# A sandwich layer on eight cores: transposes in two places, a shared last norm, and a down projection that opens with four columns together

## The chip, the cores and the metric

The program runs on the eight cores of one Trainium2 chip. Each core takes 1024 of the 8192 tokens with all the weights, and no core talks to another. The metric is device microseconds of the slowest core. The kernel before takes 4603.58 us (median of 3 runs, 4602.13 to 4604.21).

## The reference

One layer, with x of 2 x 4096 tokens by 4096 columns:

```
x = x + layernorm(attn(layernorm(x)))
x = x + layernorm(ffn(layernorm(x)))
attn: conv of width 3 (4096 -> 3 x 1024), heads, causal softmax in blocks of 128,
      output weights, projection 1024 -> 4096
ffn:  hidden = silu(x gate) * (x up), out = hidden down     (11008 hidden, rank-16 terms on each)
```

The parts that the change touches are the projection, the norm that feeds the ffn, the down product and the norm of its result.

## The kernel before

Every engine runs one program, written out by hand as Python loops; semaphores order the engines, and what stands in a program is issued in that order. A core has 8 blocks of 128 tokens for attention, and two halves t of 512 tokens for the ffn.

**Projection** (`pe_proj`). For each block b, TensorE computes eight pieces fb of 512 columns into six of the PSUM banks; ScalarE copies them out (`s_evac`); VectorE takes statistics, adds the residual into `xh`, and takes the statistics of that. ScalarE then normalizes the two halves h of the block into four tiles `tm` (`s_g_apply`). TensorE transposes the `tm` of block b-2 in four groups, all after piece fb = 1 of block b, through two banks (`BT[6]`, `BT[7]`); ScalarE copies each group into `xln2` (`s_g_copies`). Group 2 needs the bank of group 0, and group 3 that of group 1, to be copied out.

**Entry into the ffn** (`pe_up`, `v_act_sums`). After the last block come its transposes, a rank-16 product over `xln2` for each half (`pe_lora_a`), and, on VectorE, sums and differences of `xln2` (`sx`, and in place) for a product scheme that needs fewer multiplications. The gate and up products then run in two phases for 86 steps; phase 2 needs the sums `usb` of VectorE.

**Down** (`pe_down`). The hidden values lie in DRAM (`hid_d`) and are loaded for each half in groups of 8 chunks of 128 rows (`hid0g`, `hid1g`, 1 MB each). The weights come as pieces of 8 tiles (256 KB) through a ring of six buffers, `hring`, refilled by SyncE as TensorE frees one. A column dc is 128 output features, 11 pieces b; a half has 32 columns, each summed in bank dc % 2. Column 0 also forms the rank-16 product of the hidden chunks (the L555 matmuls), which needs every group for the first time. Each finished column goes ScalarE (`gsil`), TensorE (transposes), VectorE (`ffn`).

**Last norm.** For half 0, four row groups are normalized during the columns of half 1 (`J_DC`), each with a 2 MB load of the residual into one of two buffers `jx`, a shift on ScalarE, four quarters on VectorE, and a 2 MB store. For half 1 this comes after the last column; a load waits for the store out of the same buffer (`y_last_load`).

SyncE's queue carries, in the order written, nearly all loads, so a ring piece issued behind a 1 MB or 2 MB load follows it.

Of the kernel before, what the change touches and what calls it, by code (L numbers as in the profile page):

```python
# [23 lines left out]
NT = 2  # L24
# [68 lines left out]
def build_nc():  # L93
# [106 lines left out]
    jx = [carve(f"jx{i}", O_JX + i * 16384, [128, D], F32) for i in range(2)]  # L200
# [13 lines left out]
    def hch(t, k):  # L214
# [9 lines left out]
             "pjg ev f_bn f_ag f_va f_sd f_ri f_nm f_add g_bn g_ag g_va g_sd g_ri g_nm g_ap gt gtc "  # L224
# [16 lines left out]
    JX = [es.enter_context(nc.semaphore(f"sem_jx{i}")) for i in range(2)]  # L241
    OS = [es.enter_context(nc.semaphore(f"sem_o{i}")) for i in range(2)]
# [279 lines left out]
    def pe_up(pe):  # L522
        pe_lora_a(pe, 0)
        pe_g_transposes(pe, NB - 1)
        pe_lora_a(pe, 1)
        for u in range(NU):
            pe_phase1(pe, u, 0)
            if u == 0:
                pe.wait_ge(S["xc"], 1)
                pe.wait_ge(S["gtc"], 32)  # L530
                pe.matmul(PX[:, :], band[0:64, 4 * WP:4 * WP + 128], xy[0:64, :],
                          start=True, stop=True).then_inc(S["xs"], 1)
            pe_phase1(pe, u, 1)
            for i in range(4):
                pe_phase2(pe, u, i)

    def pe_down(pe, t):
        c0 = t * N_DN
        for dc in range(DC):
            n = t * DC + dc  # L540
            if n == 0:
                pe.wait_ge(S["r5"], NU)
                pe.wait_ge(S["r2"], NU)
                pe.wait_ge(S["mb"], NU)
            elif n >= 2:
                pe.wait_ge(S["dns"], n - 1)
            for b in range(11):
                ks = range(8 * b, min(8 * b + 8, MCH))
                if dc == 0:
                    for k in ks:  # L550
                        g = group_of(t, k)
                        if k == ks[0] or k == h_groups[t][g][0]:
                            pe.wait_ge(HT[g], 16 if t == 0 or g == 11 else 32)
                        j = k % 4
                        m = pe.matmul(B[2][32 * j:32 * j + RK, :], lora[:, 1024 + k * RK:1024 + (k + 1) * RK], hch(t, k),  # L555
                                      start=(k < 4), stop=(k >= MCH - 4), tile_position=(0, 32 * j))
                    if b == 10:
                        m.then_inc(S["xd"], 1)
                ch = c0 + dc * 11 + b
                w = hring[ch % H_SLOTS]  # L560
                pe.wait_ge(HS[ch % H_SLOTS], 16 * (ch // H_SLOTS + 1))
                for ti, k in enumerate(ks):
                    i = pe.matmul(B[dc % 2][:, :], w[:, ti * 128:(ti + 1) * 128], hch(t, k),  # L563
                                  start=(k == 0), stop=False)
                if b == 10:
                    if dc == 0:
                        pe.wait_ge(S["xdc"], 4 * (t + 1))
                    i = pe.matmul(B[dc % 2][:, :], w[:, 768:896], xabuf[:, :], start=False, stop=True)  # L568
                i.then_inc(S["hring"], 1)
                if b == 1 and dc > 0:  # L570
                    pe_down_transposes(pe, n - 1)
        pe_down_transposes(pe, t * DC + DC - 1)
# [256 lines left out]
    def v_proj(ve):  # L829
        for b in range(NB + 1):  # L830
            if b == NB:
                ve.wait_ge(S["gtc"], 16)
                ve.wait_ge(S["pjg"], NB * 8)
                v_sx5(ve, 0)
                v_sx5(ve, 1)
# [122 lines left out]
    def v_down(ve, t):  # L958
        ve.wait_ge(S["xd"], t + 1)
        for j in range(4):  # L960
            ve.tensor_copy(xabuf[32 * j:32 * j + RK, :], B[2][32 * j:32 * j + RK, :]).then_inc(S["xdc"], 1)
# [104 lines left out]
    def s_proj(sc):  # L1066
        for b in range(NB + 1):
            if b >= 2:
                if b == 6:

                    sc.wait_ge(X2[3], 32)
                s_g_copies(sc, b - 2)
            if b < NB:
                for fb in range(6):
                    s_evac(sc, b, fb)
            if b > 0:
                s_sqrt(sc, "g", b - 1, st2[(b - 1) % 2])
            if b < NB:
                s_evac(sc, b, 6)
            if b > 0:  # L1080
                s_g_apply(sc, b - 1, 0)
            if b < NB:
                s_evac(sc, b, 7)
                s_sqrt(sc, "f", b, st[b % 2])
            if b > 0:
                s_g_apply(sc, b - 1, 1)

# [26 lines left out]
    def s_up(sc):  # L1114
        s_g_copies(sc, NB - 1)
# [20 lines left out]
    def s_down(sc, t):  # L1136
        for dc in range(DC):
            n = t * DC + dc
            sc.wait_ge(S["hring"], t * N_DN + (dc + 1) * 11)
            if n >= 2:  # L1140
                sc.wait_ge(S["dnt"], n - 1)
            sc.copy(gsil[:, (dc % 2) * 512:(dc % 2 + 1) * 512], B[dc % 2][:, :]).then_inc(S["dns"], 1)  # L1142
            if t == 1:
# [3 lines left out]
                if dc - 1 in J_DC:  # L1147
                    s_last_store(sc, 0, J_DC.index(dc - 1))
# [4 lines left out]
    def scalar_prog(sc):  # L1153
# [15 lines left out]
        for g in range(4):  # L1169
            for h in range(2):  # L1170
                s_last_shift(sc, 1, g, h)
            if g > 0:
                s_last_store(sc, 1, g - 1)
        s_last_store(sc, 1, 3)
# [48 lines left out]
    def y_hring(sy, n):  # L1223
        if n >= H_SLOTS:
            sy.wait_ge(S["hring"], n - H_SLOTS + 1)
        dc, b = n // 11 % DC, n % 11
# [3 lines left out]
    def sync_prog(sy):  # L1230
# [46 lines left out]
        sy.wait_ge(S["g_ap"], 16)  # L1277
# [11 lines left out]
        y_hring(sy, 0)  # L1289
        y_hring(sy, 1)  # L1290
        for g in range(1, 6):
            y_hidden(sy, 0, g)
            if g < 5:
                y_hring(sy, g + 1)
        sy.wait_ge(S["c2"], 4 * NU)
        for g in range(6, HGRP - 1):
            y_hidden(sy, 0, g)
        for n in range(6, NT * N_DN):
            y_hring(sy, n)
            if n < N_DN and n % 33 == 32 and n // 33 < 9:  # L1300
# [4 lines left out]
            if n == N_DN + H_SLOTS - 1:  # L1305

                for g in range(9, 12):
                    y_hidden(sy, 1, g)
# [7 lines left out]
        y_last_load(sy, 6)  # L1316
        y_last_load(sy, 7)
        sy.wait_ge(OS[0], 64)
        sy.wait_ge(OS[1], 64)

    def y_last_load(sy, m):
        if m >= 2:
            sy.wait_ge(OS[m % 2], 16 * (m // 2))
        sy.dma_start(jx[m % 2][:, :], x2_d[m * 128:(m + 1) * 128, :]).then_inc(JX[m % 2], 16)
# [160 lines left out]
```

## Time and profile before

| | |
|---|---|
| median of 3 runs | 4603.58 us |
| profiled execution, its own time | 4602.23 us |
| its span on the slowest core (core 2) | 4600.7 us |
| PE busy | 4411.4 us (96%), 21157 instructions |
| DVE, ACT busy | 1834.5 us (40%), 550.0 us (12%) |
| chain that ended last, share of PE | 91% |
| chain, share of DMA | 4% |

The span is read from the first to the last instruction of a core, in microseconds from its start. In the timeline, a row is a run of equal instructions: start, length, engine, line, output and inputs, count, and in brackets how long the engine had been idle and what ended that. The projection lies at 942 to 1110 us of core 2, the entry into the ffn at 1110 to 1160, the gate and up products until 3266, the first half of down until 3904, the second until 4542, and the last norm of the second half from there to the end.

### The profile page before, as it was taken

To read this page: it belongs to the slowest core of one execution; us is meant where nothing else is said; L and a number is where in the kernel's file an instruction comes from. 1 tells how busy PE (TensorE), PEld (TensorE's weight loads), DVE (VectorE), ACT (ScalarE), POOL (GpSimd) and SP (SyncE) were. 2 spreads that over 40 slices of the span, in tenths; PEclk is the share of its full clock that TensorE was granted. 3 is DMA by queue.
4 is the path that set the end of the run, shared out by engine and by line. 5 is a ranking of instruction groups with operands and counts; after the bars stand their busy time and mean duration, and the time that the engine had idled before them with its cause. 6 is when DMAs were issued, how large, how long until landed. Compare 5 with 4: busy or idle time off the path is not lost.

```text
span 4600.7 us, 57439 instructions; the slowest of 8 cores (4564.7 to 4600.7 us)
## 1 busy us (share of the span) xinstructions
PE 4411.4 (96%) x21157; PEld 1992.7 (43%) x21157; DVE 1834.5 (40%) x3456; ACT 550.0 (12%) x1021; POOL 4.2 (0%) x11
## 2 busy tenths in 40 slices
PE   5999999898999999999999999999899999999994
PEld 3444444433444444444444444444344444344442
DVE  7444444657555555555555555555200000001002
ACT  7000000545010010010010010010000000000001
POOL 0000000000000000000000000000000000000000
PEclk8999999988999999999999999999999999999997
DMA  6444445145444444444444444444655555676654
GB/s 195 115 116 114 114 116 179 38 153 184 130 144 134 144 144 134 144 144 134 144 143 135 144 142 136 144 141 137 201 169 169 167 168 159 181 217 185 183 150 172
DMA packets 256475, 685.80 MB, mean 149 GB/s; under 512 B 25542, under 2 KB 33862, under 8 KB 244166
## 3 DMA queue, kind: packets, MB, share of 16 engines
q1 hardware_dynamic: 242780, 641.29, 46.7%
q10 hardware_dynamic: 13424, 40.85, 2.3%
q8 instruction: 176, 2.88, 0.2%
q14 instruction: 95, 0.78, 0.1%
HBM read 625.94 MB, written 56.10 MB: 148 GB/s over the span
## 4 chain that ended last, share of the span: by engine, by line
PE 91%; DMA 4%; ACT 2%; DVE 2%; issue 1%; DVEq 0%; SPq 0%; POOLq 0%; ACTq 0%
PE bank L511 26%; PE bank L563 24%; PE bank L304 14%; PE bank L485 7%; PE bank L496 6%; PE bank L490 6%; DMA hring<-dn_s 3%; PE bank L454 2%; PE bank L324 1%; PE bank L388 1%; PE bank L518 1%; PE bank L280 1%; ACT tm L1062 0%; DMA xw<-xs 0%; PE bank L348 0%
## 5 line engine op out<-in xcount | busy, mean ns | idle before, releaser
L511 PE MATMUL bank<-xln,usb 128*128 128x512 bf16 x5504 | 1202.0, 379 | 1.7 <-DVE usb L897 1.7
L511 PEld LDWEIGHTS bank<-xln,usb 128*128 128x128 bf16 x5504 | 538.5, 98 | 651.4 <-issue 2.2
L563 PE MATMUL bank<-hid1g,hring 128*128 128x512 bf16 x2752 | 609.9, 380 | 16.0 <-DMA hring<-dn_s 16.0
L563 PE MATMUL bank<-hid0g,hring 128*128 128x512 bf16 x2752 | 609.2, 380 | 11.7 <-DMA hring<-dn_s 11.7
L965 DVE COPY ffn<-bank 128x512 bf16<-128x512 bf16 x64 | 27.2, 425 | 1120.8 <-PE bank L583 1120.8
L563 PEld LDWEIGHTS bank<-hid1g,hring 128*128 128x128 bf16 x2752 | 266.8, 98 | 339.3 <-issue 27.9
L563 PEld LDWEIGHTS bank<-hid0g,hring 128*128 128x128 bf16 x2752 | 267.7, 98 | 333.6 <-issue 20.4
L304 PE MATMUL bank<-vt,raw 128*128 128x512 bf16 x1536 | 362.8, 379 | 1.7 <-DVE vt L625 1.7
L304 PE MATMUL bank<-vt,gsum 128*128 128x512 bf16 x1536 | 362.8, 379 | 0.0
L895 DVE TENSOR_TENSOR usb<-rawb 128x512 bf16<-128x512 bf16 x344 | 145.5, 423 | 465.6 <-DMA rawb<-gu_s 280.8
L485 PE MATMUL bank<-sx,rawa 128*128 128x512 bf16 x1376 | 326.0, 380 | 0.0
L490 PE MATMUL bank<-sx,rawa 128*128 128x512 bf16 x1376 | 325.1, 379 | 0.0
L496 PE MATMUL bank<-sx,usa 128*128 128x512 bf16 x1376 | 325.1, 379 | 0.0
L896 DVE TENSOR_TENSOR usb<-rawb 128x1024 bf16<-128x1024 bf16 x344 | 234.9, 683 | 0.0
L304 PEld LDWEIGHTS bank<-vt,raw 128*128 128x128 bf16 x1536 | 150.2, 98 | 183.0 <-issue 2.0
L304 PEld LDWEIGHTS bank<-vt,gsum 128*128 128x128 bf16 x1536 | 150.3, 98 | 181.2
L906 DVE TENSOR_TENSOR wbuf<-bank,rfive 128x512 f32<-128x512 f32 x86 | 59.5, 691 | 369.9 <-PE bank L496 369.9
L649 DVE TENSOR_TENSOR gsum<-raw 128x512 bf16<-128x512 bf16 x192 | 81.2, 423 | 310.7 <-PE bank L304 268.0
L490 PEld LDWEIGHTS bank<-sx,rawa 128*128 128x128 bf16 x1376 | 134.6, 98 | 162.3
L496 PEld LDWEIGHTS bank<-sx,usa 128*128 128x128 bf16 x1376 | 134.6, 98 | 162.4
L485 PEld LDWEIGHTS bank<-sx,rawa 128*128 128x128 bf16 x1376 | 127.5, 98 | 161.8 <-issue 19.9
L1142 ACT CAST gsil<-bank 128x512 bf16<-128x512 f32 x64 | 37.4, 585 | 1233.0 <-PE bank L568 1233.0
(131 smaller groups left out, 2720.1 us busy)
## 6 DMA issues: line engine op xcount, KB each, us to landing
hring<-dn_s SPq DMA_DIRECT2D x640, 256.0 KB, 2.8
rawb<-gu_s SPq DMA_DIRECT2D x258, 512.0 KB, 3.6
rawa<-gu_s SPq DMA_DIRECT2D x172, 512.0 KB, 5.8
raw<-conv_s SPq DMA_DIRECT2D x192, 384.0 KB, 3.2
rawb<-gu_s SPq DMA_DIRECT2D x86, 544.0 KB, 5.2
hid_d<-hstage ACTq DMA_DIRECT2D x43, 512.0 KB, 2.7
xw<-xs SPq DMA_DIRECT2D x18, 1024.0 KB, 7.8
xh<-xs SPq DMA_DIRECT2D x16, 1024.0 KB, 7.9
```

Source lines behind the costliest of these rows:

```text
L280: i = pe.matmul(bank[:, q * 4 * WP:q * 4 * WP + 4 * n], xb[w % 2][0:rows, dc * 128:(dc + 1) * 128], band[0:rows, 0:4 * WP].rearrange("p (i ...
L304: i = pe.matmul(bank[m][:, :], src[:, d, :], vt[:, m, dc, :], start=(dc == 0), stop=(dc == DC - 1))
L454: i = pe.matmul(B[e % 6][:, :], amix[b // 4][:, kc, (b % 4) * 128:(b % 4 + 1) * 128], pj[:, fb, kc, :], start=False, stop=(kc == 7))
L485: m = pe.matmul(M5[:, :], w[:, k // 4, 1, (k % 4) * 128:(k % 4 + 1) * 128], sx5[:, 8 * i + k, :], start=(i == 0 and k == 0), stop=(i == 1 ...
L490: m = pe.matmul(M2[:, :], w[:, k // 4, 0, (k % 4) * 128:(k % 4 + 1) * 128], sx2[:, 8 * i + k, :], start=(i == 0 and k == 0), stop=(i == 1 ...
L496: m = pe.matmul(M1[:, :], us1[n % U1_SLOTS][:, k // 4, (k % 4) * 128:(k % 4 + 1) * 128], sx1[:, 8 * i + k, :], start=(i == 0 and k == 0), ...
L511: m = pe.matmul(bank[:, :], u2(n, quad)[:, k * 128:(k + 1) * 128], rhs[:, 4 * i + k, :], start=(i == 0 and k == 0), stop=False)
L563: i = pe.matmul(B[dc % 2][:, :], w[:, ti * 128:(ti + 1) * 128], hch(t, k), start=(k == 0), stop=False)
L649: ve.tensor_tensor(u[:, 1, :], w3[:, 0, :], w3[:, 1, :], op=ALU.add).then_inc(S["gs_u"], 1)
L895: ve.tensor_tensor(u2(n, 3), w2(n, 3), w2(n, 0), op=ALU.add).then_inc(S["s2"], 1)
L896: ve.tensor_tensor(u[:, 0:1024], w[:, 1024:2048], w[:, 0:1024], op=ALU.subtract).then_inc(S["s2"], 1)
L906: ve.tensor_tensor(w[:, :], M1[:, :], r5[u % 2][:, :], op=ALU.subtract).then_inc(S["ma"], 1)
```

## The change

Five edits. (1) In the projection the transposes of block b-2 go to two places, groups 0 and 1 after piece 1, groups 2 and 3 after piece 4, and so do ScalarE's copies. (2) For the last block, ScalarE normalizes one half and VectorE the other, and the four copies alternate between them; VectorE's first sums move behind the norm. (3) In half 0 of down the first four columns run together, piece by piece, in four banks; their results are transposed during column 4. (4) Hidden groups are loaded among ring pieces. (5) The last norm has four residual buffers: the loads for row groups 6 and 7 are issued during the columns of half 1, and stores go out in halves of 1 MB. To make room, `O_H1B`, `O_FFN1` and `O_JX` move.

```diff
-    def pe_g_transposes(pe, b):
-        for grp in range(4):
+    def pe_g_transposes(pe, b, grps):
+        for grp in grps:
             n = b * 4 + grp
-            pe.wait_ge(S["g_ap"], b * 2 + grp // 2 + 1)
+            if b == NB - 1 and grp >= 2:
+                pe.wait_ge(S["g_av"], grp - 1)
+            else:
+                pe.wait_ge(S["g_ap"], b * 2 + grp // 2 + 1)
...
                 if fb == 1 and b >= 2:
-                    pe_g_transposes(pe, b - 2)
-        pe_g_transposes(pe, NB - 2)
+                    pe_g_transposes(pe, b - 2, (0, 1))
+                if fb == 4 and b >= 2:
+                    pe_g_transposes(pe, b - 2, (2, 3))
+        pe_g_transposes(pe, NB - 2, range(4))
...
+    def down_order(t):
+        lead = 4 if t == 0 else 0
+        return ([(dc, b) for b in range(11) for dc in range(lead)]
+                + [(dc, b) for dc in range(lead, DC) for b in range(11)])
...
     def v_act_sums(ve):
+        b = NB - 1
+        s, x = st2[b % 2], xh(2 * b + 1)
+        ve.wait_ge(S["g_nm"], b + 1)
+        ve.wait_ge(S["gt"], 4 * b)
+        for q in range(2):
+            ve.tensor_scalar(tm[2 + q][:, :], x[:, q * 1024:(q + 1) * 1024], s[:, 52:53], s[:, 53:54],
+                             op0=ALU.mult, op1=ALU.add).then_inc(S["g_av"], 1)
+        ve.wait_ge(S["gtc"], 16)
+        ve.wait_ge(S["pjg"], NB * 8)
+        v_sx5(ve, 0)
+        v_sx5(ve, 1)
+        ve.wait_ge(S["gtc"], 4 * NB - 3)
+        g_copy(ve, ve.tensor_copy, NB - 1, 1)
         v_sx5(ve, 2)
+        ve.wait_ge(S["gtc"], 4 * NB - 1)
+        g_copy(ve, ve.tensor_copy, NB - 1, 3)
         v_sx5(ve, 3)
...
-    def s_g_copies(sc, b):
+    def g_copy(eng, copy, b, grp):
         t, off = b // 4, (b % 4) * 128
-        for grp in range(4):
-            sc.wait_ge(S["gt"], b * 4 + grp + 1)
-            sc.copy(xln2[t][:, grp * 8:(grp + 1) * 8, off:off + 128],
-                    BT[6 + grp % 2].rearrange("p (c t) -> p c t", t=128)).then_inc(S["gtc"], 1)
+        eng.wait_ge(S["gt"], b * 4 + grp + 1)
+        copy(xln2[t][:, grp * 8:(grp + 1) * 8, off:off + 128],
+             BT[6 + grp % 2].rearrange("p (c t) -> p c t", t=128)).then_inc(S["gtc"], 1)
...
-        y_hring(sy, 0)
-        y_hring(sy, 1)
-        for g in range(1, 6):
+        for n in range(4):
+            y_hring(sy, n)
+        y_hidden(sy, 0, 1)
+        y_hring(sy, 4)
+        y_hring(sy, 5)
+        for g in range(2, 6):
             y_hidden(sy, 0, g)
-            if g < 5:
-                y_hring(sy, g + 1)
         sy.wait_ge(S["c2"], 4 * NU)
-        for g in range(6, HGRP - 1):
-            y_hidden(sy, 0, g)
         for n in range(6, NT * N_DN):
             y_hring(sy, n)
+            if n in (7, 11, 15, 19):
+                y_hidden(sy, 0, 6 + (n - 7) // 4)
...
+            if n == J_LOADS[3] + 33:
+                y_last_load(sy, 6)
+                y_last_load(sy, 7)
...
     def y_last_load(sy, m):
-        if m >= 2:
-            sy.wait_ge(OS[m % 2], 16 * (m // 2))
+        if 2 <= m < 6:
+            sy.wait_ge(OS[m % 2], 32 * (m // 2))
+        elif m == 6:
+            sy.wait_ge(S["j_res"], 16)
```

ScalarE's program for one block of the projection before: L1050 copies transposed groups into `xln`, L1044 empties the pieces, L990 is a square root, L1062 the norm.

```order
L1050 COPY xln_90<-bank 128x8x128 x4
L1044 COPY attn<-bank 128x512 x6
L990 ACTIVATE st<-st 128x1
L1044 COPY attn<-bank 128x512
L1062 ACTIVATE tm_88<-xh_82,st 128x1024
```

And now, with the lines of the changed file (L1089 copies groups, L1084 empties pieces, L1030 the root, L1105 the norm):

```order
L1089 COPY xln_90<-bank 128x8x128 x2
L1084 COPY attn<-bank 128x512 x4
L1089 COPY xln_90<-bank 128x8x128 x2
L1084 COPY attn<-bank 128x512 x2
L1030 ACTIVATE st<-st 128x1
L1084 COPY attn<-bank 128x512
```

Two of the four copies have moved behind the fourth piece; the number of instructions is the same.

SyncE's queue at the start of down before: from the sixth ring piece (`hring_126`) over hidden groups 5 to 9 (the groups are `hid0g_132` to `hid0g_141`) to the seventh piece, the first that reuses a buffer (`hring_121`):

```order
L1228 DMA hring_126<-dn_s 128x1024
L1221 DMA hid0g_137<-hid_d 128x4096
L1221 DMA hid0g_138<-hid_d 128x4096
L1221 DMA hid0g_139<-hid_d 128x4096
L1221 DMA hid0g_140<-hid_d 128x4096
L1221 DMA hid0g_141<-hid_d 128x4096
L1228 DMA hring_121<-dn_s 128x1024
```

And now, where the groups are `hid0g_134` to `hid0g_143`:

```order
L1279 DMA hring_126<-dn_s 128x1024
L1272 DMA hid0g_136<-hid_d 128x4096
L1272 DMA hid0g_137<-hid_d 128x4096
L1272 DMA hid0g_138<-hid_d 128x4096
L1272 DMA hid0g_139<-hid_d 128x4096
L1279 DMA hring_121<-dn_s 128x1024
L1279 DMA hring_122<-dn_s 128x1024
L1272 DMA hid0g_140<-hid_d 128x4096
L1279 DMA hring_123<-dn_s 128x1024
```

The seventh ring piece stood behind ten groups and stands behind six; a group now follows every four pieces.

The last two residual loads in SyncE's queue before, at the end of the program:

```order
L1228 DMA hring_126<-dn_s 128x1024
L1228 DMA hring_121<-dn_s 128x1024
L1228 DMA hring_122<-dn_s 128x896
L1324 DMA jx_130<-x_d 128x4096
L1324 DMA jx_131<-x_d 128x4096
```

And now, in column 22 of half 1:

```order
L1279 DMA hring_126<-dn_s 128x896
L1279 DMA hring_121<-dn_s 128x1024
L1380 DMA jx_132<-x_d 128x4096
L1380 DMA jx_133<-x_d 128x4096
L1279 DMA hring_122<-dn_s 128x1024
```

The pair has moved ahead of the last 109 ring pieces, into two buffers of its own.

## Rows read from the trace of the kernel before

**Rows 1.** Cores: span, mean granted clock.

```profile
core 0: 4588.8 us, clock 0.981
...
core 2: 4600.7 us, clock 0.976
```

**Rows 2.** Windows of core 2: busy times, granted clock, DMA share, GB/s.

```profile
940.00:1090.00 150.00, 143.98 (x669) 59.74 (x667) 100.78 (x163) 76.83 (x111) 0.00 (x0) 0.81 0.52 183
1165.00:3240.00 2075.00, 2075.00 (x9783) 925.75 (x9782) 1073.29 (x2025) 201.13 (x336) 0.00 (x0) 1.00 0.46 141
```

**Rows 3.** A window of core 3, in the projection.

```profile
1000.00:1060.00 60.00, 57.14 (x290) 24.94 (x288) 45.08 (x72) 36.43 (x50) 0.00 (x0) 0.81 0.61 204
```

**Rows 4.** Waits of PE, 975 to 1100 us: total, times, longest.

```profile
PE bank L432 <- ACT xln L1050: 6.3, 12, 1.3
```

**Rows 5.** Timeline of PE, two pieces of the projection.

```profile
988.28 4.37 PE L454 MATMUL bank<-pj,amix 128*128 128x512 bf16 x16
```

**Rows 6.** Timeline of PE, entry into the ffn.

```profile
1130.38 1.05 PE L432 MATMUL bank<-id_b,tm 128*128 128x128 bf16 x16 [2.74 <-ACT tm L1062]
...
1138.04 9.40 PE L468 MATMUL bank<-xln,lora 128*32 128x512 bf16 x32 [1.25 <-ACT xln L1050]
...
1160.05 5.12 PE L511 MATMUL bank<-xln,usb 128*128 128x512 bf16 x23 [1.72 <-DVE usb L897]
```

**Rows 7.** Timelines of DVE and ACT, entry into the ffn.

```profile
1114.23 2.36 DVE L799 TENSOR_TENSOR sx<-xln 128x2048 bf16<-128x2048 bf16 x2 [0.24 <-DVE st L793]
...
1127.76 4.64 ACT L1062 ACTIVATE tm<-xh,st 128x1024 bf16<-128x1024 f32 x4 [0.73 <-DVE st L610]
```

**Rows 8.** Groups by form, DVE and ACT: busy us, mean ns, idle before.

```profile
L778 DVE SCALAR_TENSOR_TENSOR xh<-attn,st,xh 128x2048 f32<-128x2048 f32 x16 | 36.9, 2348 | 1.2 <-DVE st L793 1.2
...
L732 DVE COPY spt<-bank 128x1024 bf16<-128x1024 bf16 x16 | 11.0, 686 | 14.6 <-PE bank L359 14.6
...
L1050 ACT COPY xln<-bank 128x1024 bf16<-128x1024 bf16 x32 | 30.6, 1008 | 0.7 <-PE bank L432 0.7
```

**Rows 9.** Timeline of PE, first column of down.

```profile
3265.84 0.61 PE L555 MATMUL bank<-hid0g,lora 128*16 128x512 bf16 x8
3266.38 1.90 PE L563 MATMUL bank<-hid0g,hring 128*128 128x512 bf16 x8
...
3281.92 0.61 PE L555 MATMUL bank<-hid0g,lora 128*16 128x512 bf16 x8 [2.50 <-DMA hid0g<-hid_d]
...
3313.35 0.38 PE L568 MATMUL bank<-xabuf,hring 128*128 128x512 bf16 x1 [1.70 <-DVE xabuf L961]
```

**Rows 10.** Window of core 2, start of down.

```profile
3254.00:3282.00 28.00, 23.91 (x142) 9.32 (x144) 7.44 (x13) 0.00 (x0) 0.00 (x0) 1.00 0.97 312
```

**Rows 11.** Timeline of PE, three columns of half 1 of down.

```profile
3935.31 0.39 PE L583 MATMUL bank<-id_b,gsil 128*128 128x128 bf16 x4
...
3960.20 3.57 PE L563 MATMUL bank<-hid1g,hring 128*128 128x512 bf16 x8 [7.45 <-DMA hring<-dn_s]
3963.57 0.63 PE L583 MATMUL bank<-id_b,gsil 128*128 128x128 bf16 x4
...
3983.58 0.39 PE L583 MATMUL bank<-id_b,gsil 128*128 128x128 bf16 x4
...
4002.58 0.39 PE L583 MATMUL bank<-id_b,gsil 128*128 128x128 bf16 x4
```

**Rows 12.** Timelines of ACT and DVE, last norm.

```profile
4548.97 7.68 ACT L1094 ACTIVATE jx<-jx,st 128x2048 f32<-128x2048 f32 x4 [1.64 <-DVE st L871]
...
4571.16 2.00 ACT L1094 ACTIVATE jx<-jx,st 128x2048 f32<-128x2048 f32 x1 [14.51 <-DMA jx<-x_d]
...
4551.07 9.65 DVE L878 SCALAR_TENSOR_TENSOR jx<-ffn,st,jx 128x1024 f32<-128x1024 bf16 x8 [1.90 <-ACT jx L1094]
```

**Rows 13.** Windows of core 2, last norm.

```profile
4556.00:4560.00 4.00, 0.00 (x0) 0.00 (x0) 4.00 (x4) 0.65 (x1) 0.00 (x0) 0.50 0.85 356
...
4572.00:4576.00 4.00, 0.00 (x0) 0.00 (x0) 2.74 (x3) 3.05 (x2) 0.00 (x0) 0.50 1.09 459
```

More of the change, by code:

```diff
@@ L199, in build_nc, with jbuf @@
     ffn = [carve(f"ffn{t}", o, [128, 4 * D], BF16) for t, o in enumerate((O_FFN0, O_FFN1))]
-    jx = [carve(f"jx{i}", O_JX + i * 16384, [128, D], F32) for i in range(2)]
+    jx = [carve(f"jx{i}", o, [128, D], F32) for i, o in enumerate(O_JX)]
+    def jbuf(n):
+        return n % 2 if n < 4 else n - 4
     h_groups = [[(8 * g, min(8, MCH - 8 * g), O_H0 - 8192 * (g + 1) if g < 10 else O_H0 - MCH * 1024)
@@ L240, in build_nc, with j_loads @@
     HS = [es.enter_context(nc.semaphore(f"sem_h{i}")) for i in range(H_SLOTS)]
-    JX = [es.enter_context(nc.semaphore(f"sem_jx{i}")) for i in range(2)]
-    OS = [es.enter_context(nc.semaphore(f"sem_o{i}")) for i in range(2)]
+    JX = [es.enter_context(nc.semaphore(f"sem_jx{i}")) for i in range(4)]
+    OS = [es.enter_context(nc.semaphore(f"sem_o{i}")) for i in range(4)]
+    def j_loads(n):
+        return n // 2 + 1 if n < 4 else 3 if n < 6 else 1
     N_DN = DC * 11
@@ L535, in pe_up, with d_bank, d_end @@
                 pe_phase2(pe, u, i)
+    def down_order(t):
+        lead = 4 if t == 0 else 0
+        return ([(dc, b) for b in range(11) for dc in range(lead)]
+                + [(dc, b) for dc in range(lead, DC) for b in range(11)])
+    d_order = [(t, dc, b) for t in range(NT) for dc, b in down_order(t)]
+    def d_bank(n):
+        return B[n] if n < 4 else B[n % 2]
+    def d_end(n):
+        return d_order.index((n // DC, n % DC, 10)) + 1
     def pe_down(pe, t):
-        c0 = t * N_DN
@@ L539, in pe_down @@
-        for dc in range(DC):
+        for ch in range(t * N_DN, (t + 1) * N_DN):
+            _, dc, b = d_order[ch]
             n = t * DC + dc
[L541 to L548, printed above, removed]
-                if dc == 0:
[L550 to L571, printed above, removed]
@@ new lines, in pe_down @@
+            ks = range(8 * b, min(8 * b + 8, MCH))
+            if b == 0:
+                if n == 0:
+                    pe.wait_ge(S["r5"], NU)
+                    pe.wait_ge(S["r2"], NU)
+                    pe.wait_ge(S["mb"], NU)
+                elif n == 3:
+                    pe.wait_ge(S["f2"], NU)
+                elif n >= 4:
+                    pe.wait_ge(S["dns"], n - 3 if n < 6 else n - 1)
+            if dc == 0:
+                for k in ks:
+                    g = group_of(t, k)
+                    if k == ks[0] or k == h_groups[t][g][0]:
+                        pe.wait_ge(HT[g], 16 if t == 0 or g == 11 else 32)
+                    j = k % 4
+                    m = pe.matmul(B[7 - 5 * t][32 * j:32 * j + RK, :], lora[:, 1024 + k * RK:1024 + (k + 1) * RK], hch(t, k),
+                                  start=(k < 4), stop=(k >= MCH - 4), tile_position=(0, 32 * j))
+                if b == 10:
+                    m.then_inc(S["xd"], 1)
@@ new lines, in pe_down @@
+            w = hring[ch % H_SLOTS]
+            pe.wait_ge(HS[ch % H_SLOTS], 16 * (ch // H_SLOTS + 1))
+            for ti, k in enumerate(ks):
+                i = pe.matmul(d_bank(n)[:, :], w[:, ti * 128:(ti + 1) * 128], hch(t, k),
+                              start=(k == 0), stop=False)
+            if b == 10:
+                if dc == 0:
+                    pe.wait_ge(S["xdc"], 4 * (t + 1))
+                i = pe.matmul(d_bank(n)[:, :], w[:, 768:896], xabuf[:, :], start=False, stop=True)
@@ L572, in pe_down @@
+            i.then_inc(S["hring"], 1)
+            if n == 4 and b % 2 == 1 and b < 8:
+                pe_down_transposes(pe, b // 2)
+            elif n > 4 and b == 1 and dc > 0:
+                pe_down_transposes(pe, n - 1)
         pe_down_transposes(pe, t * DC + DC - 1)
@@ L960, in v_down @@
         for j in range(4):
-            ve.tensor_copy(xabuf[32 * j:32 * j + RK, :], B[2][32 * j:32 * j + RK, :]).then_inc(S["xdc"], 1)
+            ve.tensor_copy(xabuf[32 * j:32 * j + RK, :], B[7 - 5 * t][32 * j:32 * j + RK, :]).then_inc(S["xdc"], 1)
         for dc in range(DC):
@@ L1066, in s_proj @@
     def s_proj(sc):
-        for b in range(NB + 1):
+        for b in range(NB):
             if b >= 2:
@@ L1071, in s_proj @@
                     sc.wait_ge(X2[3], 32)
[L1072 to L1075, printed above, removed]
+                s_g_copies(sc, b - 2, (0, 1))
+            for fb in range(4):
+                s_evac(sc, b, fb)
+            if b >= 2:
+                s_g_copies(sc, b - 2, (2, 3))
+            for fb in range(4, 6):
+                s_evac(sc, b, fb)
             if b > 0:
                 s_sqrt(sc, "g", b - 1, st2[(b - 1) % 2])
-            if b < NB:
-                s_evac(sc, b, 6)
+            s_evac(sc, b, 6)
             if b > 0:
                 s_g_apply(sc, b - 1, 0)
-            if b < NB:
-                s_evac(sc, b, 7)
-                s_sqrt(sc, "f", b, st[b % 2])
+            s_evac(sc, b, 7)
+            s_sqrt(sc, "f", b, st[b % 2])
             if b > 0:
                 s_g_apply(sc, b - 1, 1)
+        s_g_copies(sc, NB - 2, range(4))
+        s_sqrt(sc, "g", NB - 1, st2[(NB - 1) % 2])
+        s_g_apply(sc, NB - 1, 0)
     def s_last_shift(sc, t, g, h):
@@ L1114, in s_up @@
     def s_up(sc):
-        s_g_copies(sc, NB - 1)
+        g_copy(sc, sc.copy, NB - 1, 0)
+        sc.wait_ge(S["gtc"], 4 * NB - 2)
+        g_copy(sc, sc.copy, NB - 1, 2)
         sc.wait_ge(S["f_add"], 16)
@@ L1147, in s_down @@
                 if dc - 1 in J_DC:
-                    s_last_store(sc, 0, J_DC.index(dc - 1))
+                    for h in range(2):
+                        s_last_store(sc, 0, J_DC.index(dc - 1), h)
         sc.preload_act_table(AF.Sqrt)
@@ L1168, in scalar_prog @@
             s_down(sc, t)
[L1169 to L1174, printed above, removed]
+        for k in range(8 + 2):
+            if k < 8:
+                s_last_shift(sc, 1, k // 2, k % 2)
+            if k >= 2:
+                s_last_store(sc, 1, (k - 2) // 2, k % 2)
     def y_raw(sy, n):
@@ L1304, in sync_prog @@
                 y_hidden(sy, 1, n // 33)
-            if n == N_DN + H_SLOTS - 1:
-                for g in range(9, 12):
-                    y_hidden(sy, 1, g)
+            if n in (N_DN - 3, N_DN, N_DN + 3):
+                y_hidden(sy, 1, 9 + (n - N_DN + 3) // 3)
             if n == N_DN + 22:
```

50 lines of the change are left out of this document (23 added, 27 removed).

## The prediction

> **What bounds the kernel now.** The page comes first: TensorE is busy 96% of the span and makes up 91% of the chain of waits, so only stretches in which TensorE waits, or has ended, can be won; the change removes no matmul. The view of the cores [rows 1] says which core to read: core 2 sets the time, 11.9 us behind core 0. The windows show where it falls behind [rows 2, 3]: in the projection cores 2 and 3 had a granted clock of 0.81, between the two levels of 0.50 (1.2 GHz) and 1.00 (2.4 GHz), and core 2 had 1.00 in the gate and up products. So the sum is made on core 2. Then the waits of TensorE by stage, and the timelines at the places that the edits touch: short waits for ScalarE's copies in the projection [rows 4], a chain over ScalarE and VectorE at the entry into the ffn [rows 6, 7], a first column of down that waits for loads [rows 9], and a last norm in which a load follows a store [rows 12]. The rest is not edited.
>
> **Transposes in two places.** Twelve waits for the copy of a bank, 6.3 us in all [rows 4]. They arise because group 2 is transposed right after group 1, while ScalarE has still to empty the bank of group 0. Now three pieces lie between, 2.2 us each (two take 4.37 us, [rows 5]), against two copies of 1.0 us [rows 8]. No instruction is added. Queued behind the moved copies is the emptying of pieces 4 and 5, which comes 2 us later for it; TensorE wants those banks only in the next block. I take 6.3 us. Bounds: 0, if ScalarE fell behind and the wait moved to the banks of the pieces, and 6.3.
>
> **The shared last norm.** Two things start earlier. The residual of the last block no longer stands behind two sums of 2.36 us together [rows 7], so the norm starts at 1125.4 instead of 1127.76. And ScalarE does half of the 4.64 us; the first transposes, at 1130.38 before [rows 6], come at about 1128.1. VectorE's half is two tensor_scalar on 1024 elements, an operation that the trace does not show; the nearest form takes 2348 ns for 2048 elements [rows 8], so 1.17 us each, done by 1127.8. The copies then alternate, 1.0 us on ScalarE and 0.69 on VectorE [rows 8], each waiting for the one before: with transposes and semaphores about 5.4 us, so the second rank-16 product starts at 1133.5 instead of 1138.04. But now VectorE is late: behind its last copy, at 1133.2, stand sums of some 10.6 us, so phase 1 starts at 1143.9 and not at 1142.9, when the product ends; before, the product ended at 1147.4. The differences and the first `usb`, 12.4 us more on VectorE, gated phase 2 before [rows 6] and gate it again, at 1156.3 against 1160.05. The term is 3.7 us. Bounds: 0, if the moved sums cost what the copies give, and 5.5.
>
> **Four columns together.** Before, column 0 ended at 3313.57, 47.7 us after its start at 3265.84 [rows 9], and three more columns of 19.0 us (3983.58 to 4002.58, [rows 11]) end at 3370.6. With no wait but the 1.70 us for `xabuf`, the four would take 10 x 0.54 + 0.41 us for the rank-16 rows (3265.84 to 3266.38, [rows 9]), 4 x 18.8 for the pieces, and that wait: 82.7 us, until 3348.5, so at most 22 us are to be won. What is left is the queue. Group 5 let TensorE go at 3281.92 [rows 9], and twelve transfers were in by then; the same twelve are ahead of the seventh piece now, in another order. TensorE has work for 2 x 0.54 + 6 x 1.73 us, until 3277.3, and waits until 3282.8: 5.5 us. At 312 GB/s [rows 10], less what the last hidden store and group 10 take through ScalarE's queue, I estimate 270 for this one: 0.9 us a piece, 3.9 a group. Piece 8, behind pieces 6 and 7 and a group, lands at 3288.5, where TensorE would come at 3286.8: 1.7 us. Piece 12 lands as TensorE comes for it, and from there a group and four pieces (2.1 MB) take 6.7 to 7.8 us against 7.5 of matmuls. The clock falls in the first wait (matmuls of 446 ns stood behind one of 7.45 us, [rows 11]), but slow matmuls then fill part of the second; I allow 1.5 us. 22 - 5.5 - 1.7 - 1.5 gives 13 us. Bounds: 0, if loads bind throughout, and 22. The emptying and transposing of columns 0 to 3 is about 1 us each, beside the 18.8 us of column 4.
>
> **Loads for row groups 6 and 7.** This part costs. The two loads of 2 MB stand ahead of a ring piece that TensorE wants five pieces, 8.7 us, later. The same pair at the same place of a column is in the trace: loads 0 and 1, behind ring piece 22 of half 1. TensorE waited 7.45 us, and two columns took 28.26 and 20.01 us instead of 19.0 [rows 11]: 10.3 us. That pair stays; the new one adds as much. Bounds: 6 and 14. Groups 9 to 11 of half 1, now at three places, cost nothing: each delays a piece by some 3.5 us of the 8.7.
>
> **The last norm.** Before, ScalarE waited 14.51 us for a load behind a store [rows 12], and once more for the next. Now all four residuals are there. ScalarE's eight shifts take 15.4 us (four are 7.68) and VectorE's sixteen quarters at 1.206 us (eight are 9.65) end at 4570.4 [rows 12]; the first store goes at 4554.7, after the third shift. The 8.39 MB take 23.6 us at 356 GB/s and 18.3 at 459 [rows 13]. With 2 us to land, the stores end at 4580.3 at the lower rate; at the higher, VectorE and the last 1 MB decide, 4575.5. I take the lower, since that window holds a store alone: 20.4 us less than 4600.7. Bounds: 8, at half of 459, and 25.
> The Trainium skill's page "DMA: Bandwidth & Descriptors" (section Bandwidth) gives each core about 358 GB/s while both cores of a memory domain stream, and more to a core alone. By that figure the stores end at 4580 and the 25 is out of reach; the window at 356 agrees with it, the one at 459, where a load ran beside a store, does not.
>
> **The sum.** 6.3 + 3.7 + 13 - 10.3 + 20.4 = 33.1 us less. The profiled execution took 4602.2 (a span of 4600.7 and 1.5 around it), so 4569.1; the median of the runs shown is 1.4 above it: 4570.5.
>
> **The rivals.** (B) The loads bind the start of down throughout, since four columns ask for four times the pieces in the same time, and the term is 0: 4583.5. For it: a DMA share of 0.97 there [rows 10]. Against it: once the groups are in, about at piece 20, 1 MB of pieces for 7.5 us of matmuls is 140 GB/s. (C) Cores 2 and 3 are not held at 0.81 this time, and a core like core 0 sets the end, 11.9 us lower [rows 1]: 4558. Nothing in the change speaks for it but that the waits, and so the load, are others. (D) Eight cores store at once and each gets half of 459 GB/s: the stores last 36.5 us, 13 more than in the sum: 4583.5. Against it: the stores of before fell together on several cores too. (E) Slower: the 0.81 outlasts the projection, because TensorE no longer pauses in it. The place is the start of the gate and up products; the price is 273 ns a matmul (4.37 us for 16, [rows 5]) instead of 216 (18.8 for 87), a fifth of the stretch, so the 33.1 us are gone once it lasts 160 us longer, and at 300 us the time is 4633. Against it: the gate and up products kept TensorE full at 1.00 [rows 2].
> The Trainium skill's page "TensorE: Matmul & The Clock Gate" (section "Seeing it yourself") describes a peak-current limiter that holds the clock of a whole die at 13/16 while dense matmuls last on it. By it the gate and up products should run at that clock before and after, and a denser projection could only lower it on more cores. This trace agrees with the ratio, 0.81, and not with the rest: 1.00 in the denser stage [rows 2].
>
> **How the numbers follow.** Forecast 0.62, B 0.15, C 0.10, D 0.07, E 0.06. The likeliest is 4570.5. With its bounds not all at one end it reaches from 4560 to 4583; C and the better ends go down to 4553, B and D with a dearer pair of loads up to 4589, and outside lie E and the corners of the others. About 0.2% (9 us) is what a measurement can tell from no change. Faster by more than that are the first four cases but for 0.02 of B and D: 0.92. Of E 0.02 is within it and 0.04 slower: 0.04 and 0.04.
>
> **What would show it.** In the changed profile: no waits for `xln` in blocks 2 to 7; phase 2 of the first step still waiting for VectorE, and 10 us earlier; in the first four columns two waits for ring pieces of together 7 us, and none after the sixth group; in column 22 of half 1 a wait of 7 us with a low clock behind it; at the end no load, and stores one behind the other until 38 us after the last transposes. It would be wrong with waits for ring pieces all through the first four columns, with more than 14 us lost in column 22, or with another core than 2 or 3 at the end.

## The result, and the profile after

The changed kernel takes 4550.15 us (median of three undisturbed runs, 4547.54 to 4550.64; 4550.4 with the disturbed fourth) against 4602.85 for the kernel before: ratio 0.9886, 95% interval 0.9867 to 0.9906. That is faster, as forecast, but 20 us below the forecast of 4570.5 and some 3 us below the range. (In some executions of most kernels half of the chip ran slower; the others are the undisturbed ones, and the medians below are theirs.)

The starts of instructions in the timelines give an account by stage, on the core that sets the end:

| stage (us) | before, core 2 | after, core 3 | difference | forecast |
|---|---|---|---|---|
| until the projection starts | 942.83 | 940.95 | -1.9 | 0 |
| projection | 167.10 | 134.63 | **-32.5** | -6.3 |
| to the first rank-16 product | 8.95 | 8.95 | 0 | 0 |
| from there to phase 2 | 41.17 | 36.72 | -4.5 | -3.7 |
| gate and up products | 2105.79 | 2105.80 | 0 | 0 |
| down, first four columns | 104.89 | 95.13 | -9.8 | -13, with the next |
| down, fifth column | 19.00 | 19.67 | +0.7 | |
| down, the rest to the last transposes | 1152.35 | 1169.33 | +17.0 | +10.3 |
| last norm and stores | 58.62 | 37.42 | -21.2 | -20.4 |
| span | 4600.7 | 4548.6 | -52.1 | -33.1 |

The cores of the changed kernel (span, mean granted clock). Cores 2 and 3 are no longer apart from the others in clock, which answers to [rows 1]:

```profile
core 0: 4522.3 us, clock 0.987
core 1: 4534.9 us, clock 0.985
core 2: 4548.2 us, clock 0.985
core 3: 4548.6 us, clock 0.985
```

Windows of core 3 after (stretch, its length, busy times and counts of PE, PEld, DVE, ACT and POOL, granted clock, DMA share, GB/s), in the projection and in the gate and up products, to set beside [rows 2, 3]: the first now shows 1.00 where 0.81 stood.

```profile
960.00:1060.00 100.00, 100.00 (x584) 46.42 (x584) 93.08 (x152) 70.41 (x101) 0.00 (x0) 1.00 0.63 232
1125.00:3220.00 2095.00, 2095.00 (x9878) 934.62 (x9877) 1082.61 (x2041) 205.11 (x342) 0.00 (x0) 1.00 0.46 140
```

The timeline of PE after, core 3, one block of the projection (start, length, engine, line, operation, count): transposes (L444) stand at two places and no bracket, that is no wait, stands behind them; sixteen matmuls take 3.63 us where [rows 5] had 4.37. From one pair of transposes to the same of the next block it is 17.31 us.

```profile
989.29 3.63 PE L466 MATMUL bank<-pj,amix 128*128 128x512 bf16 x16
992.76 1.06 PE L444 MATMUL bank<-id_b,tm 128*128 128x128 bf16 x16
...
999.69 1.06 PE L444 MATMUL bank<-id_b,tm 128*128 128x128 bf16 x16
...
1010.07 1.06 PE L444 MATMUL bank<-id_b,tm 128*128 128x128 bf16 x16
```

The entry into the ffn after, PE on core 3, for [rows 6]. Between the second rank-16 product (L482) and phase 2 (L525), phase 1 waits 0.22 us for a sum, phase 2 1.43 us for `usb`.

```profile
1084.53 8.49 PE L482 MATMUL bank<-xln,lora 128*32 128x512 bf16 x32
...
1098.80 9.86 PE L482 MATMUL bank<-xln,lora 128*32 128x512 bf16 x32 [1.41 <-DVE xln L1089]
1108.87 1.89 PE L499 MATMUL bank<-sx,rawa 128*128 128x512 bf16 x8 [0.22 <-DVE sx L835]
...
1121.25 7.07 PE L525 MATMUL bank<-xln,usb 128*128 128x512 bf16 x32 [1.43 <-DVE usb L937]
```

The first four columns of down after, for [rows 9]. Two waits for ring pieces, the first at the seventh piece, with slow matmuls behind it (6.51 us for 16, where 3.63 is the other rows' time; the granted clock from 3245 to 3249 us was 0.50); then none.

```profile
3235.14 3.63 PE L592 MATMUL bank<-hid0g,hring 128*128 128x512 bf16 x16
3245.56 6.51 PE L592 MATMUL bank<-hid0g,hring 128*128 128x512 bf16 x16 [6.80 <-DMA hring<-dn_s]
...
3253.71 7.07 PE L592 MATMUL bank<-hid0g,hring 128*128 128x512 bf16 x32 [1.10 <-DMA hring<-dn_s]
...
3321.80 0.38 PE L597 MATMUL bank<-xabuf,hring 128*128 128x512 bf16 x1
```

Half 1 of down after, for [rows 11]: the wait of loads 0 and 1, and now one like it for loads 6 and 7, in column 22. From the transposes in column 22 back to those of the column before it is 28.90 us instead of 19.0, so 9.9 us are lost there.

```profile
3913.27 3.57 PE L592 MATMUL bank<-hid1g,hring 128*128 128x512 bf16 x8 [8.40 <-DMA hring<-dn_s]
...
4294.58 0.39 PE L614 MATMUL bank<-id_b,gsil 128*128 128x128 bf16 x4
...
4320.34 3.31 PE L592 MATMUL bank<-hid1g,hring 128*128 128x512 bf16 x8 [8.31 <-DMA hring<-dn_s]
4323.48 0.39 PE L614 MATMUL bank<-id_b,gsil 128*128 128x128 bf16 x4
```

The end after: first ACT's shifts, its first and its last store issues, then DVE's quarters in one run, for [rows 12]; then two windows of 4 us, for [rows 13]. The load is gone, and the stores run one behind the other.

```profile
4518.08 5.79 ACT L1141 ACTIVATE jx<-jx,st 128x2048 f32<-128x2048 f32 x3 [1.64 <-DVE st L911]
4522.74 0.34 ACTq L1147 DMA_DIRECT2D out<-jx  x1
...
4534.70 5.12 ACTq L1147 DMA_DIRECT2D out<-jx  x3
...
4520.18 19.22 DVE L918 SCALAR_TENSOR_TENSOR jx<-ffn,st,jx 128x1024 f32<-128x1024 bf16 x16 [1.90 <-ACT jx L1141]
```

```profile
4524.00:4528.00 4.00, 0.00 (x0) 0.00 (x0) 4.00 (x4) 3.65 (x2) 0.00 (x0) 0.50 1.01 406
...
4540.00:4544.00 4.00, 0.00 (x0) 0.00 (x0) 0.00 (x0) 0.00 (x0) 0.00 (x0) 0.50 1.01 352
```

### The profile page after: what moved, and what is told of

It is laid out like the page before. It is cut to its first block, busy times and chain, and to the rows that moved or that the text cites. A ratio compares the mean times of both kernels' runs of the same rounds, so it can differ in the third digit from the quotient of the medians.

```text
span 4548.6 us, 57458 instructions; the slowest of 8 cores (4522.3 to 4548.6 us)
## 1 busy us (share of the span) xinstructions
PE 4384.6 (96%) x21157; PEld 1986.3 (44%) x21157; DVE 1836.9 (40%) x3460; ACT 544.9 (12%) x1017; POOL 4.2 (0%) x11
## 4 chain that ended last, share of the span: by engine, by line
PE 92%; DMA 3%; DVE 2%; ACT 1%; issue 1%; DVEq 0%; SPq 0%; ACTq 0%
PE bank L525 26%; PE bank L592 25%; PE bank L313 15%; PE bank L499 7%; PE bank L504 6%; PE bank L510 6%; DMA hring<-dn_s 3%; PE bank L466 2%; PE bank L289 1%; PE bank L333 1%; PE bank L397 1%; PE bank L532 1%; DMA hw<-qk_s 1%; ACT vt L1048 0%; PE bank L357 0%
## 5 line engine op out<-in xcount | busy, mean ns | idle before, releaser
L525 PE MATMUL bank<-xln,usb 128*128 128x512 bf16 x5504 | 1202.0, 379 | 1.4 <-DVE usb L937 1.4
L525 PEld LDWEIGHTS bank<-xln,usb 128*128 128x128 bf16 x5504 | 538.5, 98 | 651.1 <-issue 1.9
L592 PE MATMUL bank<-hid1g,hring 128*128 128x512 bf16 x2752 | 612.2, 381 | 30.7 <-DMA hring<-dn_s 30.6
L510 PEld LDWEIGHTS bank<-sx,usa 128*128 128x128 bf16 x1376 | 134.6, 98 | 162.3
L1193 ACT CAST gsil<-bank 128x512 bf16<-128x512 f32 x64 | 37.5, 585 | 1240.9 <-PE bank L597 1231.7
```

The source lines that it names most:

```text
L510: m = pe.matmul(M1[:, :], us1[n % U1_SLOTS][:, k // 4, (k % 4) * 128:(k % 4 + 1) * 128], sx1[:, 8 * i + k, :], start=(i == 0 and k == 0), ...
L525: m = pe.matmul(bank[:, :], u2(n, quad)[:, k * 128:(k + 1) * 128], rhs[:, 4 * i + k, :], start=(i == 0 and k == 0), stop=False)
L592: i = pe.matmul(d_bank(n)[:, :], w[:, ti * 128:(ti + 1) * 128], hch(t, k), start=(k == 0), stop=False)
```

## The experiments

Two theories of the projection term stood against each other. S: the edit removes the 0.81 as well as the waits. W: the 0.81 is a state of the chip that the edit doesn't touch, and the edit takes the waits alone; as first put, 6 us of them. The single edits ran on one chip, with the kernel before beside them. Where two neighbouring cores (0 and 1, 2 and 3, and so on) have a mean clock at least 0.003 below the median of the eight, I say that a pair is behind; medians are given over runs without one, too. For the kernel before that is 4594.2 (16 of its 20 undisturbed runs; with all 20 it is 4594.6).

**Edit 1 alone.**

```
-                    pe_g_transposes(pe, b - 2)
...
+                    pe_g_transposes(pe, b - 2, (0, 1))
+                if fb == 4 and b >= 2:
+                    pe_g_transposes(pe, b - 2, (2, 3))
...
-                s_g_copies(sc, b - 2)
+                s_g_copies(sc, b - 2, (0, 1) if b < NB else range(4))
...
+                if b >= 2:
+                    s_g_copies(sc, b - 2, (2, 3))
```

> Edit 1 alone: transposes and copies of block b-2 in two places, the rest as before. Theory S (the split removes the 0.81 clock too): all cores run the projection at 1.00 with a block period of 17.3 us, the wait for xln is gone in blocks 2 to 7, and the time falls by 25 to 30 us, to about 4574. Theory W (waits alone; 0.81 on cores 2 and 3 is a state of the chip that the edit does not touch): a pair of cores is still at 0.81, its period falls from 22.1 to 21.1 us, and the time falls by 6 us, to about 4597.

Measured: 4573.7 us, ratio 0.9967 (0.9942 to 0.9992); 4572.0 over the five runs without a pair behind, so 22 us less. All eight cores of the profile ran the projection in 134.6 us. But in three of eight runs a pair was behind, at a clock of 0.974 to 0.978, and the time was 4594.7 to 4603.5 (with a pair behind, four runs of before took 4599.4 to 4624.0). The gain is near that of S, the pairs speak for W: the edit does not keep them from falling behind. So I put W anew: on cores at full clock the waits that go, with what follows them, are worth 19 to 24 us, not 6.

**Edits 3 and 4 alone.**

```
-        for dc in range(DC):
+        for ch in range(t * N_DN, (t + 1) * N_DN):
+            _, dc, b = d_order[ch]
...
```

SyncE's order of the pieces and groups is that of the change.

> Edits 3 and 4 alone (four first columns together, hidden groups among ring pieces), the rest as before. Theory F (the term of the forecast): two waits for ring pieces of together 7 us in the first four columns and none after; 10 to 13 us less, about 4591. Rival B (loads bind throughout): no gain, 4603. The projection is as before: theory S wants a granted clock of 0.81 on some cores there again, theory W leaves it open on which run it falls.

Measured: 4583.2, ratio 0.9983 (0.9963 to 1.0003); 4582.5 without a pair behind, 11.7 less. The four columns take 89.3 to 93.9 us on the eight cores, against 101.5 to 105.4 where edit 1 alone ran. Rival B falls. The untouched projection tells more here: none of its eight cores is at 0.81, it takes 154.7 to 158.2 us, and core 4 shows what a wait can cost on a core that is not held at 0.81. The timeline of PE, edits 3 and 4 alone, core 4:

```profile
976.77 1.06 PE L432 MATMUL bank<-id_b,tm 128*128 128x128 bf16 x16
980.39 0.61 PE L432 MATMUL bank<-id_b,tm 128*128 128x128 bf16 x8 [2.56 <-ACT xln L1066]
981.29 1.01 PE L432 MATMUL bank<-id_b,tm 128*128 128x128 bf16 x8 [0.30 <-ACT xln L1066]
982.24 0.61 PE L450 MATMUL bank<-pb,ones 32*128 32x512 bf16 x2
983.18 5.66 PE L454 MATMUL bank<-pj,amix 128*128 128x512 bf16 x15 [0.33 <-issue]
```

A wait of 2.56 us, and behind it fifteen matmuls of 5.66 us, where other blocks have 3.40; the granted clock from 983 to 986 us was 0.50, the level of 1.2 GHz.

**Edit 5 alone.**

```
-    jx = [carve(f"jx{i}", O_JX + i * 16384, [128, D], F32) for i in range(2)]
+    jx = [carve(f"jx{i}", o, [128, D], F32) for i, o in enumerate((O_JX, O_JX + 16384, O_FFN0, O_FFN0 + 16384))]
...
+            if n == J_LOADS[3] + 33:
+                y_last_load(sy, 6)
+                y_last_load(sy, 7)
...
```

The stores go out in halves, too.

> Edit 5 alone (four residual buffers, loads 6 and 7 in column 22 of half 1, stores in halves), the rest as before. Forecast: tail 20 us shorter, 10 us lost in column 22: 10 us less, about 4593. Rival D (stores of eight cores at half rate): 3 us more than before. If the pair costs 14 us and more, as the larger sum of ring waits after suggests: about 4597. In the projection 0.81 on some cores again by theory S; left open by theory W.

Measured: 4582.0, ratio 0.9981 (0.9964 to 0.9998); 4581.2 without a pair behind, 13 less. The last norm takes 35.8 to 36.7 us on all cores; with the tail untouched it took 58.5 to 62.0 (edit 1 alone). The rest of down takes 1164.3 to 1166.7 us against 1151.3 to 1157.2 there, so the pair of loads costs some 11 us, close to the 10.3. D falls. The wait and the slow matmuls behind it, PE on core 5 of this kernel:

```profile
4350.84 3.57 PE L570 MATMUL bank<-hid1g,hring 128*128 128x512 bf16 x8 [8.65 <-DMA hring<-dn_s]
4354.21 0.63 PE L590 MATMUL bank<-id_b,gsil 128*128 128x128 bf16 x4
```

**Edit 2 alone.**

```
+        for q in range(2):
+            ve.tensor_scalar(tm[2 + q][:, :], x[:, q * 1024:(q + 1) * 1024], s[:, 52:53], s[:, 53:54],
+                             op0=ALU.mult, op1=ALU.add).then_inc(S["g_av"], 1)
...
```

> Edit 2 alone (last block's norm on ScalarE and VectorE, copies alternating), the rest as before. Forecast 3.7 us less, by the trace of after 4.4: about 4598.5. Rival: the sums of VectorE that move behind the norm cost what the copies give, 4603. In the projection 0.81 on some cores again by theory S; left open by theory W.

Measured: 4589.6, ratio 1.0004 (0.9971 to 1.0038), which alone decides nothing; 4589.2 without a pair behind, 5 less. The stage account does decide: from the first rank-16 product to phase 2 it is 36.6 to 36.9 us on eight cores, against 40.9 to 41.8 with the norm untouched.

**The change undone in one part.** The changed kernel with `pe_g_transposes(pe, b - 2, range(4))` and the copies at one place again.

> Changed kernel with transposes and copies of the projection back in one place. Theory W: on cores at full clock, waits of 2.05 and 0.30 us in each block from 2 to 7 and in some blocks slow matmuls behind them; the projection takes 153 to 158 us instead of 134.6, the time is 4560 to 4570. On a pair at 0.81, if there is one: 0.72 and 0.23 us a block and 167 us. Theory S (0.81 belongs to this order): a pair at 0.81 again.

Measured: 4569.8 in one run, on a third chip, 19.9 us more than the changed kernel has there (4549.9, below). The projection takes 153.6 to 157.8 us, no core at 0.81. Waits of PE on core 2 of this kernel, 940 to 1105 us (total, times, longest), and a window of that core:

```profile
PE bank L444 <- ACT xln L1087: 18.6, 12, 4.3
```

```profile
960.00:1060.00 100.00, 86.95 (x506) 41.08 (x513) 81.73 (x131) 63.55 (x90) 0.00 (x0) 0.98 0.59 201
```

So four other profiles with transposes in one place (32 cores) have no core at 0.81. S falls, and W as put anew stands: the waits are 18.6 us on a core that is not held at 0.81 (4.3 of them at block 6's own transposes, which both kernels have), and the 0.81 of [rows 2, 3] came with that execution. That a pair behind in an untraced run is the same thing as that 0.81 is likely, but not shown.

**The changed kernel again**, beside the next kernels on a second chip (not that of the single edits, as the expectation has it), and once more on the third.

> The changed kernel once more, on the chip of the runs of single edits. Theory W (the 0.81 clock on a pair of cores comes and goes whatever the kernel; the edit takes 19 to 24 us of waits and what follows them): where no pair of cores falls behind, 4547, which is 47 us under the 4594 of before. If the edits added up exactly (22 + 12 + 13 + 5 us), 4542.

> The changed kernel in five rounds on the same chip: 4541 to 4550 where no pair of cores is behind, 0.989 of before.

Measured: 4543.4 (two undisturbed runs) beside 4594.4 of before; then 4549.9 (two) beside 4599.7, ratio 0.9895 (0.9874 to 0.9916). The single edits' sums, 22 + 12 + 13 + 5 = 52 us, are about what the whole gives, 50 to 51, though on other chips. No pair was behind on these two chips.

**Two orders of SyncE's queue, on the changed kernel.** Residual loads in pieces of 512 columns behind every second ring piece; and at the start only groups 0 to 2 ahead of the seventh piece.

```
+J_FROM = (6, 24, 84, 114, 168, 212, 232, 250)
...
+            for m, n0 in enumerate(J_FROM):
+                c = n - N_DN - n0
+                if c % 2 == 0 and 0 <= c // 2 < 8:
+                    y_last_piece(sy, m, c // 2)
...
-        for g in range(2, 6):
-            y_hidden(sy, 0, g)
+        y_hidden(sy, 0, 2)
-            if n in (7, 11, 15, 19):
-                y_hidden(sy, 0, 6 + (n - 7) // 4)
+            if n in (7, 11, 15, 19, 23, 27, 31):
+                y_hidden(sy, 0, 3 + (n - 7) // 4)
```

A residual piece is 128 x 512, 256 KB.

> The split residual loads alone. Order theory: no ring wait over 1 us in half 1, the stretch from column 5 to the last transposes 1137 to 1140 us on every core instead of 1150 to 1172. Rival: the waits spread over more pieces, same sum.

> The order of hidden groups alone: groups 3 to 9 each behind four ring pieces. Order theory: the first four columns take 83 to 85 us (bound 82.7 with the wait for xabuf) instead of 90 to 95. Rival: the wait moves to the hidden groups, no gain.

> Changed kernel with residual loads in eight pieces of 256 KB, one behind every second ring piece, and with hidden groups 3 to 9 each behind four ring pieces. If the remaining waits of half 1 (14 to 31 us by core) come from whole loads of 2 MB ahead of ring pieces, and those at the start of down (7.9 us and a low clock) from 4 MB ahead of the seventh piece: both go, 28 us less than the changed kernel, about 4520. Rival (bandwidth in total, not the order, sets these waits): the waits move to other pieces, at most 5 us less.

> The kernel of both orders (split residual loads, hidden groups each behind four ring pieces) once more, timed in five rounds beside the changed kernel: 4506 where no pair of cores is behind, 37 us less than the changed kernel and 88 less than before.

Measured: split loads alone 4514.3 (one undisturbed run of three), the order of groups alone 4542.4 (one run), both 4506.5 (one undisturbed run of five) and, on the third chip, 4510.5 (four undisturbed runs, 4508.2 to 4523.8), ratio to before 0.9819 (0.9799 to 0.9839); beside the changed kernel's 4549.9 that is 39 us less. Waits of PE, 3330 us to the end of down, core 3 of the changed kernel, then core 5 with split loads alone and core 5 with the order of groups alone:

```profile
PE bank L592 <- DMA hring<-dn_s: 30.6, 8, 8.4
```

```profile
PE bank L592 <- DMA hring<-dn_s: 2.0, 2, 1.1
```

```profile
PE bank L592 <- DMA hring<-dn_s: 27.2, 7, 9.0
```

The order theory holds on both counts. With split loads the rest of down takes 1132.1 to 1134.9 us on all cores, less than the 1137 to 1140 expected, and the ring waits that had stood in half 1 since before are nearly gone; the bytes are the same. The edit changes the size of the loads and their places together; which of the two counts is not split. With groups 3 to 9 each behind four ring pieces the four columns take 84.1 to 86.1 us (89.6 to 93.6 in the changed kernel on that chip). But alone this gave 1 us of time, 4542.4 beside 4543.4: half 1 lost it again (the rest of down 1164.1 to 1172.2 us, beside 1160.8 to 1169.2). With split loads it gave 8. The Trainium skill's page "DMA: Bandwidth & Descriptors" (section Bandwidth) advises transfers of at least 1 MiB; here eight of 256 KB did better than one of 2 MB, since with the same bytes the waits went: what the ring piece lacked was a place in the queue, not rate.

**Whole stores.** The changed kernel with the last norm's stores in one piece of 2 MB, issued after the fourth quarter, four buffers kept.

> Changed kernel with whole stores of 2 MB in the last norm, four buffers kept. It tells which half of edit 5 shortens the tail. If the four buffers do it (no load behind a store): the first store goes 2.5 us later, the stores still run one behind the other, tail 39 to 41 us instead of 36 to 37.5. If the halves do it: tail near 58 us.

Measured: 4550.1 in one run, beside 4549.9; tail 37.7 to 38.7 us, a little less than expected, against 36.2 to 38.0 with halves on the same chip. The four buffers shorten the tail; the halves give about 1 us. By the timeline of ACT on core 3, the first store is issued 14.0 us behind the last transposes (they start at 4510.07), against 11.6 in the profile after (4511.18), but the tail is 38.2 us against 37.4:

```profile
4524.05 0.34 ACTq L1147 DMA_DIRECT2D out<-jx  x1
...
4533.61 5.12 ACTq L1147 DMA_DIRECT2D out<-jx  x2
```

## Why the prediction was wrong

**The transposes: the step that failed.** The prediction took 6.3 us, "Bounds: 0 [...] and 6.3", from the waits of core 2 [rows 4]. The prediction has the wait end with ScalarE's copies, and so it does, but these start late: ScalarE is still in the norm of block b-1 (L1062). Core 2 ran at 0.81 [rows 2]. There the two pieces ahead of the transposes take 4.57 us instead of core 0's 3.78, while the norm takes 2.36 us on both, so ScalarE came to its copies 0.81 us behind the start of the transposes, and TensorE waited 0.72 and 0.23 us a block. PE and ACT before, core 2:

```profile
984.43 1.22 PE L432 MATMUL bank<-id_b,tm 128*128 128x128 bf16 x16
986.38 0.69 PE L432 MATMUL bank<-id_b,tm 128*128 128x128 bf16 x8 [0.72 <-ACT xln L1050]
...
982.98 2.36 ACT L1062 ACTIVATE tm<-xh,st 128x1024 bf16<-128x1024 f32 x2
985.24 3.85 ACT L1050 COPY xln<-bank 128x1024 bf16<-128x1024 bf16 x4
```

A core that was not held, in the same trace of before, shows the price that the edit removes: there the copies start 1.98 us behind the transposes. PE and ACT before, core 0, and PE's waits from 975 to 1100 us:

```profile
992.97 1.06 PE L432 MATMUL bank<-id_b,tm 128*128 128x128 bf16 x16
996.08 0.61 PE L432 MATMUL bank<-id_b,tm 128*128 128x128 bf16 x8 [2.05 <-ACT xln L1050]
996.99 0.61 PE L432 MATMUL bank<-id_b,tm 128*128 128x128 bf16 x8 [0.30 <-ACT xln L1050]
...
1012.95 1.06 PE L432 MATMUL bank<-id_b,tm 128*128 128x128 bf16 x16
...
992.68 2.36 ACT L1062 ACTIVATE tm<-xh,st 128x1024 bf16<-128x1024 f32 x2
994.95 3.76 ACT L1050 COPY xln<-bank 128x1024 bf16<-128x1024 bf16 x4
```

```profile
PE bank L432 <- ACT xln L1050: 18.6, 12, 4.3
```

Of the 18.6 us the last 4.3, at block 6's own transposes, are in both kernels; 14.3 are removable, and the projection shrank from 153.6 on core 0 to 134.6, by 19.0. The other 4.7 are gaps at the waits and slow matmuls behind them, which I have not split further. On cores where the clock fell further behind a wait it is up to 23.6 (158.2 to 134.6). On the core that sets the end the projection fell by 32.5, and the rest of that, 13.5 by the two cores of before (167.1 to 153.6), is the 0.81 that did not come again. What the edit is worth on a core held at 0.81, the case that the 6.3 was for, no trace shows.

**The core that sets the end.** Rival C said what happened to the clock, with a chance of 0.10, and put the time at 4558. Its size was wrong by the same step: it moved the end to a core like core 0 and kept core 2's 6.3 us. With core 0's own rows the sum is 4588.8 + 1.5 - 14.3 - 3.7 - 13 + 10.3 - 20.4 + 1.4 = 4550.6. That it comes so near is in part luck: from core 0 before to core 3 after the projection gave 19.0, not 14.3, and the tail 25.5, not 20.4, while the five columns gave 6.1, not 13. The row that the term needed stood in the trace of before, though. That core 3 ended last, as the prediction's sign wants it, is luck, too: it did so by ring waits (below) and not by its clock. Whether the first recorded runs of before had a pair behind is known only for the profiled one.

**The shared norm** was right: 4.5 us for 3.7. Its mechanism too, phase 2 still waits for VectorE; the tensor_scalar was cheaper than taken, 0.77 us (two in 1.54) for 1.17.

**Four columns**: the two waits came as forecast, 6.80 + 1.10 for 5.5 + 1.7. The clock behind the first cost 2.9 us (6.51 for 3.63), not 1.5, and the fifth column is 0.67 us longer with its transposes. And without any wait for a ring piece the four columns take 84.1 us (the order of groups alone, core 6), not 82.7. Together 9.1 instead of 13.

**Loads 6 and 7**: near the forecast, some 11 us for 10.3 (edit 5 alone), and 9.9 in column 22 of the changed kernel. On the slowest core after, the rest of down lost 17.0, since of its 30.6 us of ring waits 16.7 are the two pairs and the other six are more than before's; core 0 had 14.3 in all. The core that ends last is one that lost most here.

**The tail** was right: 21.2 for 20.4, and stores at 344 to 352 GB/s in the four windows of 4 us after the first, for the 356 taken. Rivals B, D and E are refuted: the loads do not bind throughout (two waits), no core's tail is longer than 37.5 us after, and the gate and up products take 2105.8 us in every profile, at 1.00.

## What to carry to other kernels

Before a wait is priced, read it on a core that is not held, as well: on a throttled core the waited-for engine looks faster, and the price can be a third of the real one (6.3 us against 19.0 here). Price each rival with rows of the core that it makes the slowest, not with the terms of another. And a ring that feeds the bottleneck wants large loads cut and spread among its pieces: here the same bytes cost 14 to 31 us of waits by core in loads of 2 MB and at most 2 us in pieces of 256 KB.

## What the runs showed of the hardware

- Two neighbouring cores can run one stage at 0.81 while the other six have 0.94 to 0.98 with the same instructions (the projection before). On the first of the three chips a pair was behind in 14 of 54 undisturbed runs, in all five kernels; on the other two chips in none of the runs of before and after. Only the profile of before shows where in the program; what sets it off stays open.
- A wait of about 2 us can be followed by several us at a granted clock of 0.50 (983 to 986 us in edits 3 and 4 alone, core 4), or not (1.00 from 1047 to 1052 us): the core with 5.66 us above had 4.60 in one block and 3.40 in another, for the same fifteen matmuls, both behind a wait of 2.05 us.
- Stores alone ran at 344 to 352 GB/s on core 3 of the changed kernel, with the same stores in the program of all eight cores, whose tails were 34.7 to 37.5 us.
